# Window masks read from one stored strip, whole-row value round trip, and moved biases, norms and key turns in a four-layer kernel

**Profile.** One profiled execution on the slowest core, in us unless ns is written; L12 is line 12 of the kernel. 1 busy time (PEld: TensorE's weight loads), 2 busy tenths in 40 slices (PEclk: granted clock), 3 DMA queues, 4 the chain that ended last, 5 costly groups with the idle time before them and its releaser, 6 DMA issues.

```text
span 150.3 us, 3914 instructions
## 1 busy us (share of the span) xinstructions
PE 113.9 (76%) x1394; PEld 87.3 (58%) x1394; DVE 109.3 (73%) x320; ACT 84.9 (56%) x236; POOL 80.6 (54%) x70
## 2 busy tenths in 40 slices
PE   0079974979993799089188658968789999999872
PEld 0058942969940663079088336655576887867751
DVE  0488927888988989894500599989758989989541
ACT  3016517028599263216897546857658788888400
POOL 7566766429678989850000043788675834645300
PEclk9999999999999779959956855899999999999999
DMA  2973999999931021678319989969999785661010
GB/s 82 238 231 81 336 327 414 423 397 430 397 130 41 34 96 37 223 256 290 98 37 236 341 271 273 352 204 263 292 350 322 204 275 176 223 213 42 35 39 35
DMA packets 30107, 32.85 MB, mean 219 GB/s; under 512 B 4873, under 2 KB 28301, under 8 KB 28830
## 3 DMA queue, kind: packets, MB, share of 16 engines
q1 hardware_dynamic: 27144, 19.30, 42.5%
q0 software_dynamic: 2528, 12.82, 23.5%
q10 hardware_dynamic: 416, 0.49, 1.0%
HBM read 29.88 MB, written 6.82 MB: 244 GB/s over the span
## 4 chain that ended last, share of the span: by engine, by line
PE 33%; DVE 31%; ACT 11%; DMA 7%; issue 7%; POOL 7%; another core or an unknown queue 2%; SPq 0%; DVEq 0%; POOLq 0%
PE bank L1084 6%; PE bank L1134 5%; PE bank L1043 4%; POOL xin_m L522 4%; DMA blkp<-in_L_cond_b,eid_i 4%; PE bank L1066 4%; PE bank L1145 4%; PE bank L1096 3%; DVE kvn_m L938 3%; DMA lens_i<-in_itok_B 3%; DVE ksn L874 3%; ACT blkp L562 2%; POOL blkp L516 2%; PE bank L1123 2%
## 5 line engine op out<-in xcount | busy, mean ns | idle before, releaser
L522 POOL TENSOR_TENSOR xin_m<-xin_m,ri 128x704 f32<-128x704 f32 x16 | 24.2, 1511 | 40.2 <-DVE ri L951 40.0
L684 ACT ACTIVATE xin_m<-kvn_m,nb 128x176 f32<-128x176 f32 x64 | 27.5, 440 | 2.4 <-DVE nb L938 2.1
L938 DVE CUSTOM_DVE_ANT_0 kvn_m<-bank,mask_m 128x176 f32<-128x176 f32 x64 | 18.0, 337 | 12.0 <-PE bank L1084 10.7
L972 DVE TENSOR_TENSOR blkp<-blkp,cst 128x512 f32<-128x512 f32 x16 | 17.1, 1114 | 1.3 <-DMA blkp<-in_L_cond_W 1.3
L692 ACT COPY x_m<-bank 128x512 f32<-128x512 f32 x16 | 9.4, 587 | 15.4 <-PE bank L1096 11.5
L1084 PE MATMUL bank<-kt_m,natQ 32*64 32x176 f32 x256 | 15.1, 355 | 3.7 <-DVE nb L938 2.1
L1043 PE MATMUL bank<-wq_m,x_m 128*128 128x256 f32 x32 | 10.8, 510 | 7.5 <-ACT x_m L608 7.5
L1043 PEld LDWEIGHTS bank<-wq_m,x_m 128*128 128x128 f32 x32 | 8.2, 262 | 11.0 <-ACT x_m L608 9.2
L495 POOL DMA_INDIRECT wr_rows<-kvn_m,row_i x8 | 12.2, 1528 | 3.6 <-issue 2.1
L1084 PEld LDWEIGHTS bank<-kt_m,natQ 32*64 32x64 f32 x256 | 9.3, 146 | 8.0 <-issue 7.4
L684 ACT ACTIVATION_READ_ACCUMULATOR xin_m<-kvn_m,nb 128x1 f32 x64 | 12.6, 196 | 0.0
(11 more groups left out here) (190 smaller groups left out, 277.7 us busy)
## 6 DMA issues: line engine op xcount, KB each, us to landing
blkp<-in_L_cond_W SPq DMA_DIRECT2D x32, 256.0 KB
v_rows<-blkp SPq DMA_DIRECT2D x3, 1024.0 KB, 9.5
wr_rows<-blkp SPq DMA_DIRECT2D x1, 1536.0 KB, 10.3
vm_m<-v_rows SPq DMA_DIRECT2D x4, 320.0 KB, 4.2
xin_m<-in_x SPq DMA_DIRECT2D x2, 512.0 KB
out<-wq_m SPq DMA_DIRECT2D x8, 128.0 KB, 2.1
vm_m<-v_rows SPq DMA_DIRECT2D x2, 384.0 KB, 4.3
vt_m<-v_rows SPq DMA_DIRECT2D x4, 120.0 KB, 4.6
```

The source lines that it names most:

```text
L522: pool.tensor_tensor(e_, e_, ri[:, p % 2, :].unsqueeze(2).broadcast_to([P, 4, KEYS]), ALU.mult).then_inc(s_pn, 1)
L684: act.activation(pr_seq(n % 2, u, j), S[:, n % 2, u, j, :], ACT.Exp, bias=nb[:, n % 2, 2 * u + j:2 * u + j + 1], scale=-1.0, accum_out=rs[ ...
L938: dve.tensor_tensor_reduce(S[:, n % 2, u, j, :], bank[2 + (2 * n + u) % 3][:, j * KEYS:(j + 1) * KEYS], mask[:, 2 * n + j, :], -SCALE, 3e3 ...
L972: tt(w_, w_, ident.unsqueeze(1).broadcast_to([P, B4, P]), ALU.add).then_inc(s_wx, 1)
```

**Old kernel.**

| what | value |
|---|---|
| median of three runs | 155.81 us (154.76 to 156.83) |
| the profiled execution | 152.06 us, span 150.3 us |
| PE, DVE, ACT, POOL busy | 113.9, 109.3, 84.9, 80.6 us |
| DMA | 32.85 MB, mean 219 GB/s |
| stage 69.4 to 83.0 us (key turns) | PE busy 9.07 of 13.60 us, DMA share 0.53 |
| stage 83.0 to 108.9 us (first passes) | PE busy 19.41 of 25.90 us, DMA share 1.01 |
| stage 108.9 to 136.7 us (later passes) | PE busy 26.97 of 27.80 us, DMA share 0.76 |
| stage 136.7 to 150.3 us (end) | PE busy 8.93 of 13.60 us, DMA share 0.09 |

**Reference program.**

```python
x = x + einsum('bct,bcd->bdt', x, W0[cond])                       # a mixing matrix per sequence
x = x + x @ W.T + ((x @ A[adapter].T) @ Bm[adapter].T) * s        # linear layer with an adapter per sequence
# layer 3: attention over a cache in blocks of 16 rows, 8 query heads, 4 key/value heads of 32
q, k, v = rope(rms(x @ Wq.T)), rope(rms(x @ Wk.T)), x @ Wv.T
pos = kv_lens[:, None] + arange(T)
k_blocks = k_blocks.at[block_tables[pos // 16], :, pos % 16, :].set(k)    # likewise v_blocks
allowed = (kpos <= pos) & (kpos > pos - 128)
p = softmax(where(allowed, q @ k_all.T * 256 ** -0.5, -inf))
x = x + (p @ v_all) @ Wo.T
x = x + einsum('bsi,bio->bso', x, W3[id]) + b3[id][:, None, :]    # one of 16 experts per sequence
```

**Patch.**

- The masks: ACT squares and DVE compares one strip of 318 distances once; the strip is stored in DRAM, and 32 DMAs of SP, each from a column offset that is read from memory, load the 176 columns of each sequence. The POOL additions, the four ACT squares and the four DVE comparisons go.
- The values leave `blkp` as whole rows, keys included (twice the bytes), and come back from the value part of them.
- The eight bias gathers go into other buffers, ahead of the loop.
- The norms of the last two query groups, which were spread over the first six passes, run ahead of the loop.
- The last six of the twelve key turns run in passes 0 to 3.
- Two of the block permutations and the zeroing of a value buffer go from DVE to ACT; the first value return no longer waits for the last masks; the last multiplication of probabilities goes from POOL to DVE, and the PE order of the last passes is written out.

```diff
...
 NE = 16
+LAST = WINDOW + BLOCK - 2
 BIG = 1e30
...
             "ident": np.eye(P),
-            "iota": r(np.arange(KEYS)),
+            "iota": r(np.arange(KEYS + LAST)),
             "inv": r(inv.astype(np.float32)),
...
             "later": c([[i < q for i in range(NWI)] for q in p]),
-            "half": c((WINDOW - 1) / 2 - p % T),
-            "neg": c(0 * p - BIG),
+            "half": c((WINDOW - 1) / 2 - LAST - p % T),
             "adapter": c(p // RANK),
...
         wr_blocks = wr_rows.rearrange("(p o) c -> p (o c)", o=BLOCK)
-        v_rows = nc.dram_tensor("v_rows", [NU, P * BLOCK, KV], F32).ap()
+        kv_rows = nc.dram_tensor("kv_rows", [NU, P, BLOCK * 2 * KV], F32).ap()
+        mask_rows = nc.dram_tensor("mask_rows", [P, KEYS + LAST], BF16).ap()
...
         x2T = x2_m[:, :].rearrange("p (c t) -> p c t", c=KC)
-        diag = x2_m[:, 0:4 * P].rearrange("p (u r) -> p u r", u=4)
         xaT = sb("xaT", [P, B * T])
+
+        be = [xaT[:, n * D:(n + 1) * D] for n in range(4)] + [natA[:, :], natB[:, :, :].rearrange("p c o -> p (c o)"),
+                                                              AT[:, :, :].rearrange("p c o -> p (c o)"), BT[:, :]]
...
         qn = qn_m[:, :].rearrange("p (n c) -> p n c", n=NT)
+        diag = qn_m[:, KC * D:KC * D + 4 * P].rearrange("p (u r) -> p u r", u=4)
         wo_s = qn_m[:, 0:KC * D].rearrange("p (c r) -> p c r", c=KC)
...
         MIX_DVE, MIX_ACT = ((0, 0), (0, 1), (0, 2), (1, 0), (1, 1)), ((0, 3), (1, 2), (1, 3))
-        KT_BANK = (3, 4, 0, 7)
+        KT_BANK = (3, 4, 0, 7, 3, 4, 7, 0, 7, 0, 7, 7)
+        KT_FREE = (0, 0, 0, 0, 1, 2, 4, 3, 7, 8, 9, 11)
         Q_BANK = (1, 2, 1, 2)
...
-        QT_STEP = {4: 4, 5: 5, 7: 6, 8: 7}
+        QT_STEP = {1: 4, 2: 5, 3: 6, 4: 7}
+        KT_STEP = {0: (6, 7), 1: (8, 9), 2: (10,), 3: (11,)}
         L1_BANK = (5, 6)
...
+            sp.wait_ge(s_spanm, 1)
+            sp.dma_start(mask_rows, span_m[:, :]).then_inc(s_spanw, 16)
+            sp.wait_ge(s_spanw, 16)
+            sp.wait_ge(s_shift, 1)
+
+            def load_mask(b):
+                x = sp.value_load(shift_i[0:1, b:b + 1], min_val=0, max_val=LAST)
+                sp.dma_start(mask[:, b, :], mask_rows[:, bass.ds(x, KEYS)]).then_inc(s_mask, 16)
+
+            for b in range(8):
+                load_mask(b)
+
...
             sp.dma_start(wr_blocks, blkw[0:NWI, :]).then_inc(s_base, 16)
+            for b in range(8, B):
+                load_mask(b)
             sp.wait_ge(s_ids, 16)
...
                 sp.wait_ge(s_patch[u], 16)
-                sp.dma_start(v_rows[u].rearrange("(p o) c -> p o c", o=BLOCK), by_o[u][:, :, 1, :]).then_inc(s_vo[u], 16)
+                sp.dma_start(kv_rows[u], blkp[u][:, :]).then_inc(s_vo[u], 16)
...
                         sp.wait_ge(s_perm[i], 1)
-                    sp.wait_ge(s_mask, 4)
                 b0, b1 = SEQS[0] * u, SEQS[0] * u + SEQS[u]
-                src = v_rows[u][0:PU[u] * BLOCK, :].rearrange("(b r) c -> r b c", r=KEYS)
+                src = kv_rows[u][0:PU[u], :].rearrange("(b j) (o k c) -> (j o) b k c", j=WB, o=BLOCK, k=2)[:, :, 1, :]
                 for i in range(2):
...
-            def distances(c):
-
-                ptt(dist[c], C("iota").unsqueeze(1).broadcast_to([P, MB, KEYS]),
-                    mid[:, MB * c:MB * c + MB].unsqueeze(2).broadcast_to([P, MB, KEYS]), ALU.add).then_inc(s_dist, 1)
-
-
-            pool.wait_ge(s_mid, 1)
-            pool.wait_ge(s_wop, KC)
-            pool.wait_ge(s_qT, 1)
-            pool.wait_ge(s_cmp, 1)
-            distances(0)
-            distances(1)
             pool.wait_ge(s_idf, 1)
...
                                         in_=kvn[:, n, :], in_offset=None, bounds_check=ROWS - 1, oob_is_err=False).then_inc(s_new, 16)
-            for kv in range(2):
-                pool.wait_ge(s_perm[0, kv], 1)
-            distances(2)
...
                                         bounds_check=NWI - 1, oob_is_err=False).then_inc(s_patch[u], 16)
-            distances(3)
             pool.wait_ge(s_eidi, 1)
-
-            def bias(n):
-                if n == 0:
-                    pool.wait_ge(s_kt, 8)
-                    pool.wait_ge(s_vo[1], 16)
-                pool.indirect_dma_start(out=be[:, n, :], out_offset=None, in_=b3,
+            pool.wait_ge(s_l1, 4)
+            for n in range(NT):
+                pool.indirect_dma_start(out=be[n], out_offset=None, in_=b3,
                                         in_offset=bass.IndirectOffsetOnAxis(ap=eid_i[:, n:n + 1], axis=0)).then_inc(s_be[n // 4], 16)
...
-            for p in range(PAIRS):
+            for p in range(PAIRS - 1):
                 pool.wait_ge(s_ri, p + 1)
...
                                    ALU.mult).then_inc(s_pn, 1)
-                if p in (2, 3):
-                    bias(2 * p - 4)
-                    bias(2 * p - 3)
-                if 4 <= p < 8:
-                    bias(p)
...
             act.activation(warm[:, 0:1], eps[:, 0:1], ACT.Sin)
+            act.wait_ge(s_cst, 16)
+            act.activation(span[:, :], C("iota"), ACT.Square, bias=C("half")).then_inc(s_span, 1)
             square = lambda j: bank[j][:, :].rearrange("p (c o) -> p c o", c=2)
...
                 act.wait_ge(s_raw[i], 16)
+                if i[0] == 2:
+                    act.wait_ge(s_base, 16)
                 act.copy(dst, src).then_inc(s_perm[i], 1)
...
-            def square_dist(c):
-                act.wait_ge(s_dist, c + 1)
-                act.activation(dist[c], dist[c], ACT.Square).then_inc(s_dsq, 1)
-
+            permute((NU, 1))
             keep_k(0)
...
             permute((0, 0))
+            keep_v(0)
+            permute((0, 1))
             keep_k(1)
-            permute((0, 1))
-            keep_v(0)
             root_k(1)
...
             keep_v(1)
-            permute((1, 1))
             act.wait_ge(s_woT, 1)
             act.copy(WoT[:, :, :], square(0)).then_inc(s_woTk, 1)
-            square_dist(0)
-            square_dist(1)
+            permute((1, 1))
             keep_x2(0)
...
             keep_qn(1)
-            square_dist(2)
             root_q(1)
+            permute((2, 1))
             keep_x2(2)
...
+
+            act.wait_ge(s_perm[2, 1], 1)
+            act.activation(vt_m[:, 0:RAW], ones[:, 0:1].broadcast_to([P, RAW]), ACT.Copy, scale=0.0).then_inc(s_vz, 1)
             root_q(2)
...
             root_q(3)
-            square_dist(3)
             act.activation(warm[:, 1:2], eps[:, 0:1], ACT.Exp)
-            for c in range(4):
+            for c in range(6):
                 if c == 0:
...
                 keep_kt(c)
-            act.wait_ge(s_mask, 1)
-            for t in range(2):
-                keep_qt(t, bank[QT_BANK[0]][:, t * D:t * D + D])
-            for c in range(4, 12):
-                keep_kt(c)
+                if c == 3:
+                    for t in range(2):
+                        keep_qt(t, bank[QT_BANK[0]][:, t * D:t * D + D])
             for t in range(2):
...
                                            accum_out=rs[:, n % 2, 2 * u + j:2 * u + j + 1]).then_inc(s_exp, 1)
+                for c in KT_STEP.get(n, ()):
+                    keep_kt(c)
                 p = n - TURN
...
             step(stt(rlen[:, :], slot[:, 0, :], -float(BLOCK), lens[:, :], ALU.mult, ALU.add))
-            dve.sem_inc(s_len, 1)
+            ts(shift_i[:, :], rlen[:, :], -1.0, float(LAST), ALU.mult, ALU.add).then_inc(s_shift, 1)
...
+
+            dve.wait_ge(s_span, 1)
+            ts(span_m[:, :], span[:, :], (WINDOW / 2) ** 2, -BIG, ALU.is_ge, ALU.mult).then_inc(s_spanm, 1)
...
             settle()
+            for u in range(NU):
+                side(cp(found[0:PU[u], 0, u:u + 1], bank[0][0:PU[u], CNT + 24 + u:CNT + 25 + u]))
             step(ts(own[:, 1:2], bank[0][0:NWI, CNT + 20:CNT + 21], float(BLOCK), None, ALU.mult))
...
             scale_down(1)
-            permute((NU, 1))
-            for u in range(NU):
-                side(cp(found[0:PU[u], 0, u:u + 1], bank[0][0:PU[u], CNT + 24 + u:CNT + 25 + u]))
-            settle()
-            step(ts(found[:, 1, :], found[:, 0, :], 0.0, float(NONE), ALU.is_equal, ALU.mult))
-            step(stt(patch_i[:, :], found[:, 0, :], -1.0, found[:, 1, :], ALU.add, ALU.add))
-            dve.sem_inc(s_pidx, 1)
             dve.wait_ge(s_norms, 32)
...
+            k_part[0][0]()
...
                     .then_inc(s_rowi, 1)
-            k_part[0][0]()
             dve.wait_ge(s_rt, 4)
...
                 piece()
-            permute((2, 0))
-            permute((2, 1))
-
-            dve.wait_ge(s_perm[2, 1], 1)
-            dve.memset(vt_m[:, 0:RAW], 0.0).then_inc(s_vz, 1)
-
-            def masks(c):
-
-                dve.wait_ge(s_dsq, c + 1)
-                stt(mask[:, MB * c:MB * c + MB, :], dist[c], (WINDOW / 2) ** 2, C("neg").unsqueeze(2).broadcast_to([P, MB, KEYS]),
-                    ALU.is_ge, ALU.mult).then_inc(s_mask, 1)
-
-            masks(0)
-            masks(1)
```

(86 more changed lines are left out.)

**Effect.** The kernel now needs 2.4% more time.

The kernel after takes 156.56 us (median of ten runs, 155.68 to 157.88); the kernel before, timed again beside it, 155.29 us (ten runs, 152.02 to 157.10). The ratio of the change to the kernel before is 1.0241, with a 95% interval of 1.0165 to 1.0318. By it the change made the kernel slower; the medians of all runs are 1.3 us apart. The profiled execution after took 155.61 us, with a span of 153.8 us (before 150.3).

The account below looks back on a forecast made before the run. Bounds: one serial path up to pass 0, then DMA engines to about 109 us. Later passes 9.5 us earlier and the end 0.8 us shorter gave 155.8 - 10.3 = 145.5 us, range 139.5 to 151.

Parts of the forecast that it names:

- passes that start 9 to 10 us earlier: Start of loop: patches 5 us earlier plus about 4.5 us from fewer key turns ahead; pass 0 starts near 74.
- a chain of expert loads that moves forward by 8 us: Expert loads behind value round trips: earlier by 5 us from the patches and some 3 us from the first value return.
- an end that is 0.8 us shorter: End of kernel: the last multiplication, now on DVE, gains another 0.8 us.
- The patches 5 us earlier: Before pass 0: without POOL's 2.56 us addition and other mask work, patches come 5 us earlier than 58.80.
- The bias wait of 6.23 us goes: In the loop: the 6.23 us wait goes, not counted in full because expert weights set the same passes.
- Doubled bytes roughly cancel against larger pieces: Value stores: the cost of twice the bytes is roughly cancelled by larger pieces.
- The strongest slower way: SP's queue: 32 mask loads at 1.9 us delay first value store from 66 to 79, giving 165 us; slower 0.06.

**Why the prediction was wrong.**

The forecast was 145.5 us, from passes that start 9 to 10 us earlier, a chain of expert loads that moves forward by 8 us, and an end that is 0.8 us shorter. The kernel took 156.56 us, 2.4% over the kernel before by the ratio.

**The main cause.** After the change the passes from the fourth to the eighth are timed by SP's serial chain of transfers: writer blocks stored, new rows scattered and patches fetched, values stored and fetched back for three units, expert weights loaded behind each of them. The change put more transfers into and beside that chain, above all the doubled bytes of the value stores and the 32 mask loads, and so moved it back by 6.8 us (the last eight expert loads of the first set are issued at 108.91 us instead of 102.13). DVE waits 14.7 us for expert weights where it waited 1.3 us, and the last inverse of DVE comes 2.4 us later (141.46 against 139.10); another 1.2 us is lost after it, at the end. Without the mask loads and with the value halves alone stored, the time fell from 156.56 to 148.64 us (one run), 7.9 us; with the bias gathers back in the passes as well it was 148.88 (three runs), and the eight loads came 8.4 us earlier. In the runs without mask loads the masks were zero, set by one POOL instruction, so what masks cost when they are made another way is not in these numbers.

**What each load costs.**
- The 32 mask loads: without them the time fell by 4.6 us, to 151.94. With them the store of the writer blocks, 1.5 MB on the same queue, lands in 16.0 us (13.9 to 16.0 in all runs with mask loads) instead of 10.3 to 10.8 in the runs without them and 10.3 in the kernel before, and POOL can't scatter before that. Issued at about the same time (31.28 us with, 31.89 without), it took 14.1 against 10.8 us; the 16.0 holds an earlier issue as well. Eight mask loads are issued ahead of it and 24 behind it, and no run tells the two apart.
- Whole rows instead of value halves: with the value halves alone stored again the time fell by 3.5 us, to 153.06; without mask loads as well, by 7.9, to 148.64.
- The bias gathers ahead of the loop: taken back to the passes alone, no gain (157.41 us); taken back after the other two, none either (148.88 against 148.64). They show in the first value store only: it takes 13.9 to 14.4 us with the gathers and half the bytes, 13.6 with the whole rows and no gathers, 13.6 to 14.3 with both, and 11.1 with neither. The two do not add. Why is open: it is not that the engines are full throughout, since the DMA share was 0.23 in the last 4 us of that store in the kernel after, and 0.22 in the last 8 us with whole rows and no gathers.

The Trainium skill, "DMA: Bandwidth & Descriptors", section "Issuing engines are not separate DMA queues", says that DMAs begun by different engines end up on the same 16 DMA engines and interleave. The runs fit this: with gathers issued by POOL beside it, a store issued by SP took 13.9 us instead of 11.1 (half the bytes and no mask loads in both, one trace each).

**The steps of the prediction, one by one.**
- *The patches 5 us earlier, since a 2.56 us addition ahead of them and DVE's and POOL's mask work go.* This step failed. They came 0.8 us later (59.58 against 58.80 us). The scatters did get quicker (from the first issue to the end of the last, 41.71 to 56.06 us before, 46.02 to 57.33 after, 14.4 against 11.3 us), but they began 4.3 us later because the writer blocks landed at 45.1 us instead of 40.9; without mask loads it was 42.7. And the addition had cost almost nothing: it stood in time in which POOL would have waited for the scatters to land, 2.25 us after the change. Even with no mask loads the first store was issued only 1.8 us earlier than before (64.17 against 65.98).
- *Passes 9 to 10 us earlier.* Right in direction: the first multiplication of probabilities started at 82.33 us instead of 87.86, 5.5 us earlier. But it was worth nothing: by the fourth pass, behind the first wait for expert weights, the lead was 0.3 us (DVE's inverse at 98.59 us against 98.92), and with all key turns put back ahead of the loop it started 5.0 us later again, and the time was 156.91 us against 156.56.
- *The bias wait of 6.23 us goes, but the expert loads limit what it gives.* The limit was named rightly and then credited with the 5 us of the patches and some 3 us from the first value return. It moved 6.8 us the other way, a miss of almost 15 us on the term that decided.
- *Doubled bytes roughly cancel against larger pieces.* They do not; this store form costs 3.5 us.
- *The strongest slower way, mask loads that keep SP busy until 79 us.* SP issued them at about 1.27 us each (24 in 30.40 us), and was done at 60.7 us, before the patches landed. Their cost was not SP's time, but that of the transfer beside which they ran.
- *0.8 us from the last multiplication on DVE.* The end grew instead. The timeline of the end, before and then after, from the last inverse of DVE to the last sum:

```profile
139.10 0.18 DVE L951 RECIPROCAL ri<-rs 128x4 f32<-128x4 f32 x1
...
147.64 0.42 DVE L958 TENSOR_TENSOR wq_m<-bank,blkp 128x256 f32<-128x256 f32 x1 [1.24 <-PE bank L1145]
```

```profile
141.46 0.18 DVE L924 RECIPROCAL ri<-rs 128x4 f32<-128x4 f32 x1
...
141.67 0.89 DVE L930 TENSOR_TENSOR xin_m<-xin_m,ri 128x704 f32<-128x704 f32 x1
...
142.03 0.29 PE L1106 MATMUL bank<-x_m,vt_m 128*32 128x64 f32 x8
...
142.81 0.41 DVE L943 COPY w_m<-bank 128x256 f32<-128x256 f32 x1
143.44 0.32 PE L1104 MATMUL bank<-x_m,vm_m 128*32 128x64 f32 x8 [1.11 <-issue]
...
151.17 0.42 DVE L937 TENSOR_TENSOR wq_m<-bank,BT 128x256 f32<-128x256 f32 x1 [1.24 <-PE bank L1128]
```

That is 8.54 us before and 9.71 after. The multiplication itself is quicker (0.89 us against 1.36 on POOL), but it now stands ahead of DVE's copy of the attention output (142.81 us), and PE's next products with the values start right behind that copy, after 1.11 us of idle PE. PE's products ahead of the copy were done at 142.32 us, so the multiplication held the copy back by about 0.5 us; the rest of the 1.2 us is open. This is read from the rows; it was not run apart.

**What stays open.** With the mask loads left out, the value halves alone stored and the gathers back in the passes, the time was 148.88 us, 3.6 us under the kernel before of that occasion (152.50; the interval of the ratio, 0.944 to 1.004, does not exclude no gain), and still 3.4 over the forecast. There the eight expert loads were issued only 1.65 us earlier than before the change, so the expert chain may still be the limit; no run shortened it further. The masks as built before, with the other parts kept, were not tried, so what the stored strip saves on the compute engines is not weighed against the 4.6 us of its loads. The norms ahead of the loop and the permutations on ACT were not run apart.

**What to carry to other kernels.**

Before crediting a change with an earlier start of a loop, look for the other chain that the loop waits on, and follow it back on its own through the queue that issues it; here a loop start 5 us later, with six key turns out of the passes, cost nothing. When work moves from a busy engine to DMA, price it at the transfer that it runs beside, not by its issue time: 32 small loads cost 4.6 us, with one store on the path lengthened by some 3 us. An operation that stands ahead of a transfer's consumer may fill time that would be a wait anyway, so its removal gives only what is left after that wait.

**What the runs showed of the hardware that was not expected.**

- Two loads on one store, doubled bytes and gathers beside it, did not add: 11.1 us with neither, 13.6 and 13.9 to 14.4 with one, 13.6 to 14.3 with both. In the last 4 us of the 14.0 of the kernel after the DMA share was 0.23.
- 32 loads of 44 KB each, issued over 40 us, stretched the landing of a 1.5 MB store on the same queue from 10.3 to 10.8 us without them to 13.9 to 16.0 us, although 24 of them were issued behind it; with the store issued at about the same time, from 10.8 to 14.1 us.
